# A two-layer graph network on one core: layer 0 gathers normalized rows from a table instead of raw rows of x

**Profile.** How to read it: one execution, slowest core, us unless ns; L and a number is a source line. 1 busy time by engine, 2 the same in 40 slices (tenths; PEclk the granted TensorE clock), 3 DMA queues, 4 the chain that set the end, 5 groups by cost and what they waited for, 6 DMA issues and landing times.

```text
span 2169.2 us, 25604 instructions
## 1 busy us (share of the span) xinstructions
PE 1308.6 (60%) x6752; PEld 1116.9 (51%) x6752; DVE 1177.7 (54%) x4231; ACT 628.4 (29%) x1545; POOL 1584.4 (73%) x1678
## 2 busy tenths in 40 slices
PE   3345455545545455454546776776776777777766
PEld 2334344334434334343436666676666666666665
DVE  5555656666655656656434555555555455555544
ACT  3333443434334343434331111111111111111111
POOL 6777777777777777777447777777777777777774
PEclk7566766777677776776667888888888888888788
DMA  4223323332332333333244344444444444444442
GB/s 101 53 58 86 88 80 86 91 82 81 91 86 79 89 86 82 86 87 88 59 117 113 103 116 112 110 113 110 113 111 113 116 107 117 110 112 113 113 115 55
DMA packets 172589, 207.56 MB, mean 96 GB/s; under 512 B 51014, under 2 KB 119333, under 8 KB 172440
## 3 DMA queue, kind: packets, MB, share of 16 engines
q0 software_dynamic: 53248, 109.16, 19.8%
q1 hardware_dynamic: 117947, 95.92, 15.6%
q10 hardware_dynamic: 1244, 0.79, 0.2%
HBM read 173.36 MB, written 32.36 MB: 95 GB/s over the span
## 4 chain that ended last, share of the span: by engine, by line
POOL 73%; issue 24%; DMA 1%; PE 1%; DVE 1%; ACT 0%; POOLq 0%; SPq 0%; DVEq 0%
POOL accs L1230 36%; POOL G L1508 15%; POOL edge L1508 15%; POOL g_more L1508 7%; DMA accs<-in_edge_weight_dram 0%; PE bank L1455 0%; DMA accs<-in_x_dram,src_t 0%; DMA p_tab<-hot 0%; PE bank L1422 0%; DMA edge<-p_tab,src_t 0%; PE bank L1712 0%; PE bank L1689 0%; PE bank L1702 0%; PE bank L1713 0%; DVE G L1257 0%
## 5 line engine op out<-in xcount | busy, mean ns | idle before, releaser
L1230 POOL DMA_INDIRECT accs<-in_x_dram,src_t x832 | 787.3, 946 | 266.0 <-issue 266.0
L1422 PE MATMUL bank<-accs 128*125 128x133 f32 x1664 | 338.1, 383 | 291.7 <-issue 258.5
L1422 PEld LDWEIGHTS bank<-accs 128*125 128x125 f32 x1664 | 321.1, 285 | 347.4 <-issue 347.4
L1679 PE MATMUL bank<-qwin,hotT 128*128 128x128 f32 x1664 | 299.9, 336 | 306.6 <-DVE hotT L1573 306.2
L1679 PEld LDWEIGHTS bank<-qwin,hotT 128*128 128x128 f32 x1664 | 253.7, 233 | 348.5 <-DVE hotT L1573 333.9
L1508 POOL DMA_INDIRECT G<-p_tab,src_t x336 | 319.3, 950 | 145.5 <-issue 103.1
L1360 ACT ACTIVATE accs<-accs,G 128x128 f32<-128x128 f32 x832 | 331.3, 481 | 226.1 <-DVE G L1275 226.1
L1508 POOL DMA_INDIRECT edge<-p_tab,src_t x336 | 318.8, 949 | 102.5 <-issue 102.5
L1257 DVE BATCH_NORM_STATS2 G<-accs 128x6 f32<-128x128 f32 x832 | 171.1, 279 | 370.1 <-DMA accs<-in_x_dram,src_t 370.0
L1637 ACT ACTIVATE rows<-rows 128x512 f32<-128x512 f32 x208 | 130.9, 629 | 676.6 <-DVE rows L1581 676.6
L1689 PE MATMUL bank<-hot,rows 128*128 128x128 f32 x1664 | 290.0, 333 | 5.1 <-ACT rows L1637 4.3
(11 more groups left out here) (157 smaller groups left out, 1467.2 us busy)
## 6 DMA issues: line engine op xcount, KB each, us to landing
qwin<-q_tab SPq DMA_DIRECT2D x416, 64.0 KB
accs<-in_x_dram,src_t POOLq DMA_INDIRECT x832, 2.6
nodew<-key_tab SPq DMA_DIRECT2D x52, 256.0 KB
nodehot<-key_tab SPq DMA_DIRECT2D x52, 256.0 KB, 3.6
p_tab<-st SPq DMA_DIRECT2D x25, 250.0 KB
p_tab<-hot SPq DMA_DIRECT2D x25, 250.0 KB
q_tab<-st SPq DMA_DIRECT2D x25, 250.0 KB
q_tab<-hot SPq DMA_DIRECT2D x25, 250.0 KB
```

Source lines behind the costliest of these rows:

```text
L1230: eng.indirect_dma_start(slot0(o % R0)[:, t, 0:D], None, x, bass.IndirectOffsetOnAxis(src_t[:, k:k + 1], 0)).then_inc(s_g0[o % R0], 16)
L1422: ins = eng.matmul(pb[SUM_BANK[o % 4]][0:CW, 0:FW], ones_of(o % HR)[:, t, :], slot0(o % R0)[:, t, :], start=t == 0, stop=t == TO - 1)
L1679: ins = eng.matmul(pb[2 + g % 2][:, t * D:(t + 1) * D], hotT[:, g % HT, t * P:(t + 1) * P], qwin[:, g % NG, t // PR, :], start=True, stop= ...
```

**Timings so far.**

| what | before |
|---|---|
| time, median of 3 | 2174.7 us (2174.56 to 2176.87) |
| the profiled execution's own time, and its span | 2171.05 us, 2169.2 us |
| busy: GpSimd (POOL) | 1584.4 us (73%) |
| busy: TensorE (PE), VectorE (DVE), ScalarE (ACT) | 1308.6, 1177.7, 628.4 us |
| mean granted TensorE clock | 0.76 of full speed |
| gathers of layer 0 (L1230), x832 | 787.3 us busy, 946 ns each, 266.0 us idle before them |
| gathers of layer 1 (L1508), x832 in three rows | 319.3 + 318.8 + 151.6 us busy |
| DMA queue of the gathers | 109.16 MB, 19.8% of 16 engines |

**Task.**

```python
h = jnp.maximum(_layernorm(x, axis=-1), 0.0)
x = x + segment_sum((h @ W.T + b)[src] * edge_weight[:, None], dst)      # layer 0
h = jnp.maximum(_layernorm(x, axis=-1), 0.0)
# layer 1: per edge, with its type t of 4
m = relu(concat(h[src], h[dst]) @ W1[t] + b1[t]) @ W2[t] + b2[t]
agg = segment_sum(m, dst)
x = x + gru(agg, h, W_ih, W_hh, b_ih, b_hh)
```

**Patch.** The rows of x are loaded in four pieces (16, 16, 14 and 4 rows on each of 125 partitions) at the start. While groups 0 to 5 gather x as before, VectorE takes the statistics of the pieces and ScalarE normalizes them; SyncE stores them to `h0_tab`. From group 6 on GpSimd gathers `h0_tab`, after one wait for all the stores, and ScalarE only multiplies by the edge weight. The gather's semaphores and those of ScalarE's scaling count halves of a group, and TensorE waits by halves. Q's matmuls move one group earlier, behind P's. Each chunk's P rows signal alone and are stored ahead of the counts and the hidden rows; the zeroing of a part of `accs` comes after them.

```diff
@@ -198,6 +198,13 @@
             return accs[:, k * TO * CW:(k + 1) * TO * CW].rearrange("p (t n) -> p t n", n=CW)
 
         K16 = A0 + 10 * ECOL
+        X1 = K16 + ECOL // 2
+        T_PIECES = ((0, 16), (16, 32), (32, 46), (46, NCH))
+        t_room = (accs[0:CW, Z0:Z0 + 16 * D], hot[0:CW, :, :, :].rearrange("p a b k -> p (a b k)"), accs[0:CW, X1:X1 + 14 * D],
+                  nodew[0:CW, :, :, :].rearrange("p a b n -> p (a b n)"))
+        t_rows = [r[:, 0:(b - a) * D].rearrange("p (c d) -> p c d", d=D) for r, (a, b) in zip(t_room, T_PIECES)]
+        assert Z0 + 16 * D <= A0 and X1 + 14 * D <= NPAD * T
+        EARLY = 6
         key16 = accs[0:PB, K16:K16 + ECOL // 2].bitcast(BF16)
         key_rows = [a[:, :, :, :].rearrange("p a b n -> p (a b n)").bitcast(BF16) for a in (nodew, nodehot)]
         h1_pair = h1b[:, 0:2, :].rearrange("p a n -> p (a n)")
...
@@ -330,6 +338,9 @@
             load_edges(eng, src, src_i, 2, "src_in")
             load_edges(eng, eweight, w_a, 4, "w_in")
             load_edges(eng, etype, typ_i, 3, "typ_in")
+            for i, (a, b) in enumerate(T_PIECES):
+                for h in HALVES:
+                    eng.dma_start(t_rows[i][h], x_lin[h, a:b, :]).then_inc(s_t[i], 16)
             eng.wait_ge(s["b0_set"], 1)
             eng.dma_start(b0_row[T:T + 1, :], b0.rearrange("(a d) -> a d", a=1)).then_inc(s["b0_in"], 16)
             for to, ap in ((w1a, W1[:, 0:D, :].rearrange("t f g -> f t g")), (w1b, W1[:, D:2 * D, :].rearrange("t f g -> f t g")),
...
@@ -1214,7 +1231,7 @@
         U_AGG, U_AGGC, U_GATE, U_RZ, U_PRE, U_TANH, U_NEW, U_OUT, U_ADD, U_ST = 1, 1, 3, 3, 5, 5, 7, 8, 9, 11
 
         SEEN0, WEIGHED0 = 3, 1
-        P_SUMS, A_SUMS, P_W0, D_X1, A_ROOT, D_NRM, P_TURN, A_HID, P_P, A_P, P_Q, D_Q = 0, 0, 1, 1, 1, 2, 2, 2, 3, 3, 4, 5
+        P_SUMS, A_SUMS, P_W0, D_X1, A_ROOT, D_NRM, P_TURN, A_HID, P_P, A_P, P_Q, D_Q = 0, 0, 1, 1, 1, 2, 2, 2, 3, 3, 3, 4
 
         def pair_at(o, after):
             c, r = divmod(o - after - 2 * (LAG + 1), 4)
...
@@ -1225,10 +1242,12 @@
             for o in range(NOCT):
                 if o >= R0:
                     eng.wait_ge(s["out0"], o - R0 + 1)
+                if o == EARLY:
+                    eng.wait_ge(s["tab"], 32 * len(T_PIECES))
                 for t in range(TO):
                     k = o * TO + t
-                    eng.indirect_dma_start(slot0(o % R0)[:, t, 0:D], None, x,
-                                           bass.IndirectOffsetOnAxis(src_t[:, k:k + 1], 0)).then_inc(s_g0[o % R0], 16)
+                    eng.indirect_dma_start(slot0(o % R0)[:, t, 0:D], None, x if o < EARLY else h0_tab,
+                                           bass.IndirectOffsetOnAxis(src_t[:, k:k + 1], 0)).then_inc(s_g0[o % R0][t // GT], 16)
 
         def f0_dve(eng):
             eng.wait_ge(s["preC"], 4)
...
@@ -1250,9 +1269,10 @@
             def edge_stats(o):
                 b = o % 2
                 sh, va, r = e_shift[b], e_var[b], e_r[b]
-                eng.wait_ge(s_g0[o % R0], 16 * TO * (o // R0 + 1))
+                for h in range(2):
+                    eng.wait_ge(s_g0[o % R0][h], 16 * GT * (o // R0 + 1))
                 if o >= 2:
-                    eng.wait_ge(s["dv0"], o - 1)
+                    eng.wait_ge(s["dv0"], 2 * o - 2)
                 for t in range(TO):
                     ins = eng.bn_stats(est[b][:, t, :], slot0(o % R0)[:, t, 0:D])
                 seq(eng, ins)
...
@@ -1324,12 +1344,17 @@
                 ins.then_inc(s["acc0"], 1)
 
             for o in range(-SEEN0, STEPS0):
-                if 0 <= o + WEIGHED0 < NOCT:
+                if 0 <= o + WEIGHED0 < EARLY:
                     edge_stats(o + WEIGHED0)
                 if o + SEEN0 < NOCT:
                     hots(o + SEEN0)
-                if 0 <= o + WEIGHED0 < NOCT:
+                if 0 <= o + WEIGHED0 < EARLY:
                     edge_scales(o + WEIGHED0)
+                if 0 <= o + 2 < len(T_PIECES):
+                    dve_scales(eng, o + 2, T_PIECES[o + 2])
+                if o + 3 < len(T_PIECES):
+                    dve_stats(eng, T_PIECES[o + 3], t_rows[o + 3], s_t[o + 3])
+                    dve_variance(eng, T_PIECES[o + 3])
                 if (p := pair_at(o, D_NRM)) is not None:
                     normalize(p)
                 if 1 <= o <= NOCT:
...
@@ -1353,12 +1378,32 @@
                 eng.wait_ge(s["e_var"], o + 1)
                 eng.activation(e_root[o % 2], e_var[o % 2], ACT.Sqrt).then_inc(s["e_root"], 1)
 
-            def weigh(o):
+            def weigh_early(o):
                 G0, sh, sc = slot0(o % R0), e_shift[o % 2], e_scale[o % 2]
                 eng.wait_ge(s["e_scale"], o + 1)
                 for t in range(TO):
                     ins = eng.activation(G0[:, t, 0:D], G0[:, t, 0:D], ACT.Relu, bias=sh[:, t:t + 1], scale=sc[:, t:t + 1])
-                ins.then_inc(s["dv0"], 1)
+                    if t % GT == GT - 1:
+                        ins.then_inc(s["dv0"], 1)
+
+            def weigh(o):
+                G0 = slot0(o % R0)
+                for h in range(2):
+                    eng.wait_ge(s_g0[o % R0][h], 16 * GT * (o // R0 + 1))
+                    for t in range(h * GT, (h + 1) * GT):
+                        ins = eng.activation(G0[:, t, 0:D], G0[:, t, 0:D], ACT.Copy, scale=w_t[:, o * TO + t:o * TO + t + 1])
+                    ins.then_inc(s["dv0"], 1)
+
+            def table_root(i):
+                if i < len(T_PIECES):
+                    act_root(eng, i, T_PIECES[i])
+
+            def table_rows_normal(i):
+                eng.wait_ge(s["stats0"], 3 * i + 3)
+                for c in range(*T_PIECES[i]):
+                    row = t_rows[i][:, c - T_PIECES[i][0], :]
+                    ins = eng.activation(row, row, ACT.Relu, bias=shift0[:, c:c + 1], scale=sd0[:, c:c + 1])
+                ins.then_inc(s["norm0_a"], 1)
 
             def sums_out(p):
                 eng.wait_ge(s["c_tr"], p + 1)
...
@@ -1384,16 +1429,24 @@
                 eng.wait_ge(s["st_p"], p * 32 + 16)
                 if p == 0:
                     eng.wait_ge(s["key_st"], 16)
+                    eng.wait_ge(s["tab"], 32 * len(T_PIECES))
+                for k in range(2):
+                    eng.activation(p_st(k), pb[PQ_BANK[k]][0:CW, :], ACT.Copy).then_inc(s["c_pe"], 1)
                 part_c = accs[:, Z0 + p * ZW:min(Z0 + (p + 1) * ZW, NPAD * T)]
                 eng.activation(part_c, nought[:, :].to_broadcast([P, part_c.shape[1]]), ACT.Copy)
-                for k in range(2):
-                    ins = eng.activation(p_st(k), pb[PQ_BANK[k]][0:CW, :], ACT.Copy)
-                ins.then_inc(s["c_pe"], 1)
-
+
+            table_root(0)
+            table_root(1)
+            table_rows_normal(0)
             for o in range(-WEIGHED0, STEPS0):
-                if o + WEIGHED0 < NOCT:
+                if o + WEIGHED0 < EARLY:
                     edge_root(o + WEIGHED0)
+                    weigh_early(o + WEIGHED0)
+                elif o + WEIGHED0 < NOCT:
                     weigh(o + WEIGHED0)
+                if o + 3 <= len(T_PIECES):
+                    table_root(o + 3)
+                    table_rows_normal(o + 2)
                 if (p := pair_at(o, A_SUMS)) is not None:
                     sums_out(p)
                 if (p := pair_at(o, A_HID)) is not None:
...
@@ -1415,10 +1468,11 @@
 
             def octet(o):
                 eng.wait_ge(s["hot0"], o + 1)
-                eng.wait_ge(s["dv0"], o + 1)
                 if o >= 4:
                     eng.wait_ge(s["acc0"], o - 3)
                 for t in range(TO):
+                    if t % GT == 0:
+                        eng.wait_ge(s["dv0"], 2 * o + 1 + t // GT)
                     ins = eng.matmul(pb[SUM_BANK[o % 4]][0:CW, 0:FW], ones_of(o % HR)[:, t, :], slot0(o % R0)[:, t, :],
                                      start=t == 0, stop=t == TO - 1)
                 ins.then_inc(s["out0"], 1)
...
@@ -1465,10 +1519,10 @@
                     times_w0(p)
                 if (p := pair_at(o, P_TURN)) is not None:
                     turned(p)
-                if (p := pair_at(o, P_Q)) is not None:
-                    rows_of(p, w1b, ("c_pe", p + 1), "c_q")
                 if (p := pair_at(o, P_P)) is not None:
                     rows_of(p, w1a, ("c_qe", p) if p else None, "c_p")
+                if (p := pair_at(o, P_Q)) is not None:
+                    rows_of(p, w1b, ("c_pe", 2 * p + 2), "c_q")
 
         def f0_sp(eng):
             c_rows = c_tab.rearrange("(c t) n -> t c n", t=T)
...
@@ -1479,18 +1533,20 @@
 
             x_rows_of(0)
             x_rows_of(1)
+            for i, (a, b) in enumerate(T_PIECES):
+                eng.wait_ge(s["norm0_a"], i + 1)
+                for h in HALVES:
+                    eng.dma_start(h0_lin[h, a:b, :], t_rows[i][h]).then_inc(s["tab"], 16)
             for p in range(NPAIR):
-                eng.wait_ge(s["c_sT"], p + 1)
```

(62 more changed lines are left out.)

**Effect.** New time over old: 1.0025, so close to no change.

The changed kernel takes 2180.45 us (median of 25 runs, 2178.04 to 2183.49); 25 runs of the kernel before, taken beside it, have a median of 2174.99 us. The ratio is 1.0025, 95% interval 1.0019 to 1.0032: slower by 5.5 us. The profiled execution took 2179.97 us, with a span of 2178.1 us, 8.9 us more than the one of before.

A forecast was written before the change was run, and what follows sets the result against it. The prediction took GpSimd's gathers, 1.25 us apart, to bound layer 0. From 2174.7 us it took off 11 at the turn and added 5.5 for the table wait: 2169 us, range 2160 to 2179.

The forecast's parts named there:

- The plan of the path: Layer 0: GpSimd's gathers bound it, statistics off VectorE save nothing; only the turn and group 6's wait touch the end.
- the wait for the table: Before group 6's gathers in layer 0: GpSimd waits 3 to 8 us, say 5.5, paid in full.
- may push all this 3 to 6 us: Start of layer 0: 3.2 MB of x queued ahead of VectorE's bases may delay the table work 3 to 6 us.
- The rest of that estimate: Table work from VectorE's start at 34.63: last piece about 83 us, its store at 85 to 86.
- the first gathers: Start of layer 0: GpSimd's gathers were taken to start from 20.8 us, 1.25 us apart.
- The turn to layer 1: Between layers, where GpSimd idles 42.38 us: about 11 us less in all.
- The sum: Turn's terms: 3, 5.6 and 1.9 less to the last matmuls, 2.5 less for P's path, 2 more for Q matmuls.
- The strongest other side in the prediction: Start and table: VectorE delayed 10 us or more, table stores crawl, GpSimd waits 16 us, 2180 us; slower had chance 0.13.

**Why the prediction was wrong.**

It said 2169 us, faster by 5.7: about 11 us saved where the layers meet, 5.5 paid in a wait for the table of normalized rows. The time was 2180.45, slower by 5.5. The plan of the path was right: GpSimd's gathers set the pace in layer 0, and the statistics taken off VectorE were worth nothing there; what counts is the wait before the first gather from the table and the turn between the layers. The sizes of the terms, and one term that was missed, turned the sign.

The main cause is the wait for the table. GpSimd, whose gathers 1.25 us apart bound layer 0, sat idle for 11.1 us before the first gather from the table. With eight instead of six groups gathering x, so that the table was needed later, that stretch was gone, the last gather of the layer came 11.4 us earlier, and the ratio to the kernel before fell from 1.0025 to 0.9986.

**The step that failed: "may push all this 3 to 6 us".** The 3.2 MB of x are issued ahead of the weights and of the chunk bases, 2 KB of numbers that VectorE needs before it can start layer 0. The prediction saw that VectorE awaits the bases, but took 3 to 6 us for it; VectorE began 11.65 us late, at 46.28 instead of 34.63. The bases make two trips through the same queue, a store and then a load that waits for it. The store went out 7.8 us late (25.30 against 17.50): SyncE's queue was held for 12.08 us on one weight load behind the 3.2 MB. The load went out 12.8 us late (37.26 against 24.45), because the store also took longer to land: the load went out 11.6 us after the store's second part, against 6.6 before. The Trainium skill, "DMA: Bandwidth & Descriptors", section "Queues, rings and completion order", says that on each DMA engine the descriptors of a queue are consumed in ring order. The trace agrees as far as it goes: the store, issued behind the loads, landed 5 us slower; whether the order did it or the busy engines, no run here separates. With the loads issued behind the bases, VectorE began at 37.21 and the table was there 8.9 us earlier.

The rest of that estimate was good. The work on the table, in which VectorE and ScalarE take turns between its pieces and three early groups, was to take from 34.6 to 85 or 86, about 51 us, and it took 50.66 (46.28 to 96.94). Without the delay of 11.65 the table would have been there at 85.3.

**The term that was missed: the first gathers.** They were taken to start as before. They started at 26.04 instead of 20.83; as the first two were then quicker (before, 2.14 and 1.90 us), the third was 3.25 us late (28.73 against 25.48), and so was every one after it. With the loads of x out of the way the first gather was back at 20.55, so the loads cause it. What exactly holds GpSimd back in that time is open. The profile puts the idle time down to ScalarE's copy of `edge`, which ended at 25.86, but before the change the first gather started while ScalarE was still at these copies. What the program waits for there is the copy of the first index tile, which ended at 15.1 us (15.2 before), and a flag, written at 16.9 (16.8 before), by which it branches to this code. The shift of the due time hides that much of the table's lateness: 3.25 + 10.8 = 14.05 us is the delay of the last gather, 14.2 in the trace, where 5.5 was forecast.

**The turn to layer 1: 6.5 us saved, 11 forecast.** From the last gather to the end of the last group's matmuls it went as forecast. The last rows arrived 3.6 us after their gather's issue and not 6.8, with no store to `q_tab` issued beside it; from there to the first matmul it took 1.33 instead of 7.23; the last half group's matmuls took 2.14 and not 3.85. That is 10.8 us, 10.5 forecast. From ScalarE's copy of the last pair's sums to layer 1's first gather it took 19.50 instead of 22.17 us, 2.7 less, where 2.5 was forecast. What failed lies between the two. The sum had 2 us there, for the previous pair's Q matmuls (those for the rows of `q_tab`), which now come ahead of the last transposes. It took 3.5: those 2, and 1.5 more because the previous pair's P matmuls (for `p_tab`, which layer 1 gathers) took 3.40 and not 1.89 us; why, no run shows. And the copy then waited another 3.4 us, which the sum put at nothing. It took storing P ahead of the counts for a pure gain; but the copy of the next pair's counts goes into the very buffer that this store reads, and ScalarE waited for the store before both copies. With the counts stored first, the idle stretch of GpSimd was 31.72 us instead of 35.89, and the ratio 1.0002. The parts, 10.8 + 2.7 - 3.5 - 3.4, make 6.6, against the 6.5 of the idle stretch.

The terms of the profiled pair: +3.25 (late first gathers), +10.8 (wait for the table beyond the usual 0.3), -6.5 (turn), and +1.2 from the first gather of layer 1 to the end (1066.65 against 1065.4 us); together 8.8 of the 8.9 us between the spans. The medians differ by 5.5. The three experiments' kernels have 1066.8, 1063.4 and 1065.5 us for that last stretch, so the 1.2 is no more than it scatters. Against the forecast, the start and the table cost 8.5 us more, the turn 4.5.

The strongest other side in the prediction, the loads of x delaying VectorE by 10 us or more and GpSimd waiting 16 us, gave 2180 us. Its first half is what happened. Its second, stores of the table that crawl among the gathers, is not: the last store went out at 93.93, and the first gather from the table followed 3.0 us later. That its time came true with a wait of 11.1 us, a late start and a smaller saving at the turn is in part luck.

**What to carry to other kernels.**

Work built in the shadow of a bounding engine must be ready when that engine needs it: write down its due time and its length from its true start, and give it slack, since every microsecond of lateness is paid (here two groups more removed 11 us of waiting and gave 8.5 us back). A large load put ahead of tiny transfers delays everything that waits for them, twice if they make a round trip; put it behind them, or count the full time that the DMA engines are busy with it. Before a store is moved back to let another pass, look at who rewrites its source buffer.

**What the hardware showed that was not expected.**

- A DMA issue can hold the issuing queue for long: behind 3.2 MB of loads of x, one weight load of 256 KB kept SyncE's queue for 12.08 us. Before the change the same load took 0.50 us, though the DMA engines were nearly full then too (a share of 0.97 from 5 to 10 us), so a full share alone does not tell it.
- GpSimd's first gather moved with the load on the DMA engines, from 20.83 to 26.04 us, and back to 20.55 with the loads issued later, although nothing that it waits for in the program had moved.
- VectorE's first instruction of layer 0 follows the issue of the 2 KB load of the bases by 10.2 us before the change, 9.0 after it, and 12.8 with the loads of x issued right behind the bases. No run shows what fills that time.
- TensorE took more busy time for the same matmuls. These are the windows of 200 to 400 us, first before, then after; a group's matmuls now come in two halves that wait separately, and the mean granted clock of the stretch is 0.65 of full speed instead of 0.69, a mix of the two levels of 1.2 and 2.4 GHz in both. Which of the two causes the other was not tried; GpSimd's pace is the same in both.

```profile
200.00:400.00 200.00, 107.51 (x430) 82.42 (x430) 120.98 (x550) 80.56 (x218) 150.99 (x161) 0.69 0.31 85
```

```profile
200.00:400.00 200.00, 116.50 (x433) 84.48 (x432) 56.10 (x170) 63.16 (x195) 151.25 (x161) 0.65 0.31 85
```
